# Storing the output of a strip convolution in the layout it has on chip

### What does this kernel compute?

```python
# layer 0: attention over channels, 6 heads of 16, of q, k, v = depthwise 3x3 of a 1x1 conv
x = x + proj(softmax(norm(q) @ norm(k).T * scale) @ v)      # q, k, v from _gn(x)
# layer 1: a depthwise 3x3 conv whose weights come from the image's own channel means
xn = _gn(x)
h1 = sigmoid(batchnorm(mean(xn, (2, 3)) @ w1.T))
weight = (h1 @ w2.T + b2).reshape(B, 96, 3, 3)
x = x + depthwise3x3(xn, weight) + bias
```

### What was edited?

The output tensor becomes `(2, 24, 128, 1024)`: half, group, partition, and the four strips' rows of that partition one behind the other. A group is stored by one DMA of 128 runs of 4 KB, by Pool for even groups and by SP for odd ones; before, each of the two stored two channels, a DMA of 128 KB for each, in runs of 1 KB. The edge rows go to a second output, in one DMA, with no wait for the group stores. Six semaphores, by group modulo 6, count the stores instead of one for each queue and tile. The host puts the image together (`image`), outside the measured time.

```diff
-def build(nc, x, ..., out):
+def build(nc, x, ..., out, out_edge):
...
-        y_stored = [[sem(f"y_stored_{who}_{n}") for n in "abc"] for who in ("pool", "sp")]
+        y_stored = [sem(f"y_stored_{n}") for n in range(6)]
...
-        def store_group(eng, g, part):
+        def store_group(eng, g):
 
             eng.wait_ge(y_kept, (g + 1) * (HS // 2))
-            first = g // NG * HS * SR
-            for c in range(part * CG // 2, (part + 1) * CG // 2):
-                eng.dma_start(out[0, g % NG * CG + c, first:first + HS * SR, :].rearrange("(s r) w -> r s w", r=SR),
-                              ys[g % 3][c * SR:(c + 1) * SR, :].rearrange("p (s w) -> p s w", w=W)).then_inc(
-                                  y_stored[part][g % 3], 16)
+            eng.dma_start(out[g // NG, g % NG], ys[g % 3][:, :]).then_inc(y_stored[g % 6], 16)
...
-                    store_group(sp, n, 1)
+                    if n % 2 == 1:
+                        store_group(sp, n)
 
             sp.wait_ge(ye_tap, 2 * (TAPS - 1))
-            for first, last in ((0, EDGE_EARLY), (EDGE_EARLY, NG)):
-                for i in range(3):
-                    for stored in y_stored:
-                        sp.wait_ge(stored[i], len(range(i, NG + last, 3)) * CG // 2 * 16)
-                channels = slice(first * CG, last * CG)
-                for j in range(2):
-                    sp.dma_start(out[0, channels, SR - 1 + j:SR - 1 + j + (EDGE - 1) * SR + 1:SR, :],
-                                 ye[channels, j * EDGE:(j + 1) * EDGE, :]).then_inc(ye_stored, 16)
-            sp.wait_ge(ye_stored, 64)
+            sp.dma_start(out_edge, ye[:, :, :]).then_inc(ye_stored, 16)
+            for i in range(6):
+                sp.wait_ge(y_stored[i], len(range(i, NGH, 6)) * 16)
+            sp.wait_ge(ye_stored, 16)
...
                 if kind == "unit":
                     store_unit(n)
-                else:
-                    store_group(pool, n, 0)
+                elif n % 2 == 0:
+                    store_group(pool, n)
...
                 if g >= 3:
-                    for stored in y_stored:
-                        eng.wait_ge(stored[g % 3], g // 3 * CG // 2 * 16)
+                    eng.wait_ge(y_stored[(g - 3) % 6], ((g - 3) // 6 + 1) * 16)
...
-    out = nc.dram_tensor("out", (1, C, H, W), mybir.dt.float32, kind="ExternalOutput").ap()
-    build(nc, *args, out)
-    return np.concatenate([r["out"] for r in result.results])
+    out = nc.dram_tensor("out", (2, NG, 128, HS * W), mybir.dt.float32, kind="ExternalOutput").ap()
+    out_edge = nc.dram_tensor("out_edge", (C, 2 * EDGE, W), mybir.dt.float32, kind="ExternalOutput").ap()
+    build(nc, *args, out, out_edge)
+    return np.stack([image(r["out"], r["out_edge"]) for r in result.results])
```

More of the change, by code:

```diff
@@ L188 @@
 EDGE_LOAD, EDGE_CENTRE, EDGE_FIRST, EDGE_TAPS = NG + 1, NG + 3, NG + 7, NG + 8
-EDGE_EARLY = NG - 4
 TAP_LAGS = [(LAGS.index((dx, dy)), (1 - dy) * 3 + 1 - dx) for dx, dy in ((0, 0), (0, 1), (1, -1), (1, 0), (1, 1))]
@@ L266, in at, with build @@
     return steps.index(name) + 1
-def build(nc, x, qkv_wT, dw_t, lag_t, dw_rep, dw_v, proj_wT, w1T, bn, w2T, b2, bias, const, out):
+def build(nc, x, qkv_wT, dw_t, lag_t, dw_rep, dw_v, proj_wT, w1T, bn, w2T, b2, bias, const, out, out_edge):
     f32 = mybir.dt.float32
@@ L1535, in _, with image @@
                                          bias=par[:, g % NG, TAPS + 1:NV]).then_inc(y_kept, 1)
+def image(groups, edges):
+    strips = groups.reshape(2, NG, CG, SR, HS, W).transpose(1, 2, 0, 4, 3, 5)
+    rows = np.ascontiguousarray(strips).reshape(C, H, W)
+    for j in range(2):
+        rows[:, SR - 1 + j:SR - 1 + j + (EDGE - 1) * SR + 1:SR] = edges[:, j * EDGE:(j + 1) * EDGE]
+    return rows
 def kernel(x, L0_conv_qkv_w, L0_conv_qkv_dw_w, L0_conv_proj_w, L1_conv_w1, L1_conv_gamma, L1_conv_beta,
```

### Where does the old version spend its time?

The page is one execution under the profiler, slowest core; times in us unless marked ns, Lnnn a source line. Parts: engine busy times, 40 slices in busy tenths (PEclk is TensorE's granted clock), DMA queues, the critical chain, the costliest instruction groups (busy, mean ns, idle before and its releaser), DMA issues.

```text
span 1496.7 us, 15086 instructions; the slowest of 8 cores (1466.2 to 1496.7 us)
## 1 busy us (share of the span) xinstructions
PE 1324.7 (89%) x5691; PEld 996.3 (67%) x5691; DVE 1041.3 (70%) x895; ACT 699.6 (47%) x1271; POOL 141.2 (9%) x268
## 2 busy tenths in 40 slices
PE   6699629999999999999999999998776667898896
PEld 5588517878878878878787788774222344566674
DVE  5477325889898898988989889786454333453496
ACT  4255305565556556566555655411000232455874
POOL 2011010000000000000000000000111111222121
PEclk9799859999999999999999999998877979899998
DMA  9799401432424323333342323196999999999786
GB/s 203 175 248 266 101 15 53 114 99 83 114 64 127 86 83 95 96 106 100 91 106 85 106 64 101 45 256 153 302 309 317 307 265 281 282 228 240 223 239 174
DMA packets 84469, 239.42 MB, mean 160 GB/s; under 512 B 10403, under 2 KB 53196, under 8 KB 68836
## 3 DMA queue, kind: packets, MB, share of 16 engines
q1 hardware_dynamic: 61690, 122.13, 32.1%
q0 software_dynamic: 22480, 113.27, 26.5%
q10 hardware_dynamic: 228, 3.06, 0.6%
HBM read 159.62 MB, written 78.79 MB: 159 GB/s over the span
## 4 chain that ended last, share of the span: by engine, by line
PE 80%; DMA 12%; issue 4%; DVE 2%; SPq 1%; ACT 0%; POOL 0%; POOLq 0%; ACTq 0%; DVEq 0%
PE banks L758 43%; PE banks L978 14%; PE banks L774 7%; PE banks L933 5%; PE banks L743 5%; DMA dw_all<-in_dw_rep 3%; DMA lag_x_b<-in_x 2%; DMA v_in<-v 2%; DMA v_x<-v 2%; DMA x<-v_x 1%; DMA x<-x_in 1%; PE banks L834 1%; DMA v_sum_a<-in_x 1%; PE banks L724 1%; DMA lag_x_a<-in_x 1%
## 5 line engine op out<-in xcount | busy, mean ns | idle before, releaser
L758 PE MATMUL banks<-x_moving,x_turned 128*128 128x480 f32 x3072 | 791.4, 406 | 2.7 <-ACT x_turned L1333 2.7
L758 PEld LDWEIGHTS banks<-x_moving,x_turned 128*128 128x128 f32 x3072 | 576.2, 191 | 152.7 <-issue 64.9
L1036 DVE SCALAR_TENSOR_TENSOR v_sum_a<-v_rows_a,v_dw,v_sum_a 96x2048 f32<-96x2048 f32 (+1 forms) x136 | 304.2, 2237 | 38.5 <-ACT v_sum_a L1404 35.0
L1036 DVE SCALAR_TENSOR_TENSOR v_sum_b<-v_rows_b,v_dw,v_sum_b 96x2048 f32<-96x2048 f32 x128 | 300.4, 2347 | 36.3 <-ACT v_sum_b L1404 33.1
L1347 ACT ACTIVATE x_turned_raw<-banks 128x192 f32<-128x192 f32 (+1 forms) x187 | 71.2, 381 | 196.2 <-PE banks L743 196.2
L933 PE MATMUL banks<-v_in,out_w 96*96 96x512 f32 x216 | 116.7, 693 | 19.7 <-DMA v_in<-v 18.2
L774 PE MATMUL banks<-v_x,w_fold 96*96 96x512 f32 x256 | 131.8, 596 | 0.0
L1023 DVE TENSOR_TENSOR x_turned<-x_turned_raw,x_turned 128x1152 fp32r<-128x1152 f32 x64 | 86.5, 1352 | 62.3 <-ACT x_turned L1333 62.0
L1347 ACT ACTIVATE x_turned_raw<-banks,constants 128x192 f32<-128x192 f32 x122 | 50.7, 415 | 121.0 <-PE banks L743 120.6
L1208 DVE TENSOR_TENSOR x_in<-banks,x_in 96x1024 f32<-96x1024 f32 x54 | 64.8, 1217 | 51.4 <-PE banks L933 51.4
L933 PEld LDWEIGHTS banks<-v_in,out_w 96*96 96x96 f32 x216 | 39.2, 188 | 86.4 <-issue 55.5
(11 more groups left out here) (243 smaller groups left out, 1330.1 us busy)
## 6 DMA issues: line engine op xcount, KB each, us to landing
v_x<-in_x POOLq DMA_DIRECT2D x48, 768.0 KB, 8.6
x_in<-in_x SPq DMA_DIRECT2D x27, 768.0 KB, 17.7
v_in<-v SPq DMA_DIRECT2D x27, 768.0 KB, 20.8
x<-x_in POOLq DMA_DIRECT2D x27, 768.0 KB, 13.7
lag_x_a<-in_x SPq DMA_DIRECT2D x67, 192.0 KB, 3.9
lag_x_b<-in_x SPq DMA_DIRECT2D x67, 192.0 KB, 4.4
v<-v_sum_b POOLq DMA_DIRECT2D x16, 768.0 KB, 4.8
v<-v_sum_a POOLq DMA_DIRECT2D x15, 768.0 KB, 4.8
```

The lines of the kernel that those rows point to most:

```text
L758: ins = nc.tensor.matmul(bank(k)[:, 0:LAGN], xt[:, slot, start:start + 128], xm[:, first:first + 5, p * C:(p + 1) * C], start=(r == 0 and ...
L1036: nc.vector.scalar_tensor_tensor(o, vb[u % 2][:, dy:dy + rows, dx:dx + W], v_dw[:, t:t + 1], o, ALU.mult, ALU.add).then_inc(v_tap, 1)
```

### What were the times without the change?

| what | value |
|---|---|
| time, median of 3 runs | 1490.16 us (1483.93 to 1496.27) |
| span of the profiled execution, slowest of 8 cores | 1496.7 us |
| span of the fastest core in it | 1466.2 us |
| PE busy | 1324.7 us (89%) |
| VectorE, ScalarE, Pool busy | 1041.3, 699.6, 141.2 us |
| DMA | 84469 packets, 239.42 MB; under 2 KB 53196 |
| HBM read, written | 159.62 MB, 78.79 MB |

### Faster or slower?

The kernel needs nearly the same time, 0.44% less.

The changed kernel took 1484.01 us (median of 18 runs) against 1489.31 us for the kernel before in the same series. The ratio is 0.9956 with a 95% interval of 0.9938 to 0.9974, which is 6.6 us less (3.9 to 9.2). A second series gave 0.9954 (0.9930 to 0.9978). It is a small gain, clear of noise.

A forecast was written before the change was run, and what follows sets the result against it. Full DMA engines bind first, PE from about 1290 us, then the store drain. 5 us at the end plus 4 to 5 us from small runs and earlier loads: 1480.5 us from 1490.16, 8 in 10 between 1467 and 1490.

The forecast's parts named there:

- The cause given for the tail: Program's end: edge rows wait for the stores they overwrite; without that wait the end comes at 1491.4 instead of 1496.4, 5 us less.
- the length of the new end: After the last group's store: 1.87 MB of group and edges at 282 GB/s takes 6.6 us, behind 0.8 us of issue.
- Small runs in the stage with full DMA engines: From 1183 to 1290 us SP stores 3.3 MB: 13 us at 250 GB/s, 10 us at 325; small runs cost about 3 us.
- loads that go out earlier: SP waits only for every second group's end, so its loads go earlier, into full engines; small runs' 3 us become perhaps 5.
- The way to the slower side: A group's 512 KB in one queue delays the next group's loads; PE waits 1 us more in 24 groups: 1510 us; slower 0.05.

### Why was the prediction right and wrong?

The time was forecast at 1480.5 us from 1490.16, 9.7 us less, and within 1% as the likeliest case. It came out 6.6 us less by the ratio. Direction and range were right. The grounds were right only in part.

**The main cause.** What can be located is the tail, the end of the program behind the last matmul: from the start of ScalarE's last copy to the end of the span it took 12.4 us before and 9.1 us after, on the mean of the eight cores. That is 3.3 us, about half of the gain. The forecast said 5 us; on the even cores, of which the profiled core was one, it is 4.3 us, on the odd ones 2.3 us. It came about because the last group goes out in one store instead of four, by SP alone: the edge rows, which end the program, are issued sooner and have nothing of Pool's (GpSimd's) beside or behind them. The table has each kernel that was run, in us after the start of ScalarE's last copy, on the mean of the cores; DRAIN is the instruction with which GpSimd closes its program:

| kernel | edge rows first issued | SP has seen all land | Pool's DRAIN ends | span ends |
|---|---|---|---|---|
| before | 1.7 | 12.0 | 11.6 | 12.4 |
| before, edge rows freed of their wait | 1.5 | 10.4 | 13.5 | 13.7 |
| before, last group's four stores all by SP | 2.7 | 10.4 | 4.2 | 10.8 |
| changed, edge rows waiting as before | 1.3 | 9.1 | 0.6 | 9.5 |
| changed, stores in runs of 1 KB | 1.1 | 9.0 | 1.4 | 9.4 |
| changed | 1.1 | 8.7 | 0.6 | 9.1 |
| changed, last group by Pool | -0.6 | 8.4 | 9.3 | 9.5 |

In the four rows in which SP stores the whole last group, 8.0 to 8.2 us pass from the first issue of edge rows to the span's end, whatever their packets and whether they wait or not. What differs there is when they are issued.

**The cause given for the tail was wrong.** The forecast gave the whole saving to the wait of the edge rows for the stores that they overwrite. With that wait taken away alone, and all else as before, the tail grew from 12.4 to 13.7 us and the time was 1.0015 of that before (0.9988 to 1.0041). The data landed 1.7 us sooner, as the forecast wanted, but Pool's closing DRAIN, which it left out, then ended the program 3.1 us behind that. With the wait put back into the changed kernel the tail was 9.5 us instead of 9.1 us. So the wait is worth 0.4 us once the rest is changed. What the forecast had nearly right is the length of the new end: 7.4 us from the issue of the last group's store to the end of the span, where 8.4 us were measured. The steps from 12.4 to 9.1 us:
- Pool's share in the last group costs 1.7 us. With the last group's four stores all given to SP, in the otherwise unchanged kernel, the tail was 10.8 us. The last of Pool's 128 KB stores landed 7.6 us after its issue on the even cores and 5.8 to 5.9 us on the odd ones, beside 1.1 MB of edge rows, while the last edge rows waited for it; SP's landed in 2.0 to 2.6 us. Pool's DRAIN ends 3.4 us after its last landing, 0.8 us before the end of the kernel before.
- One store in place of four brings SP to the edge rows after 0.6 us instead of 2.0 us. The tail fell by another 1.3 us, to 9.5 us. The groups' runs of 4 KB and the edge rows' own output also came in that step; they are not what did it, since from the first issue of edge rows to the end it took 8.0 us without them and 8.2 us with them.
- The wait and the two stages of the edge rows are the last 0.4 us.

Who stores the last group matters less once it is one store. With all else changed and the last group stored by Pool in one DMA, the tail was 9.5 us, though that store took 6.8 to 7.8 us to land: the DRAIN ended 1.0 us behind it instead of 3.4 us, and SP, free of the last group, issued the edge rows 1.7 us earlier.

**Small runs in the stage with full DMA engines** (about 1150 to 1290 us). The forecast priced runs of 1 KB by comparing SP's queue (250 GB/s at full share, short packets) with Pool's (325 GB/s, longer ones), for 3 us, and made it 4 to 5 us for loads that go out earlier, from no row. Its 3 us counted about 25 stores of SP where core 4 has 20, and it said that each queue's issues for a group halve, where they fell to a quarter. After the change SP's packets were almost twice as long and its queue moved 260 GB/s; PE was busy for 67.8 us from 1150 to 1250 us against 67.6, at 283 against 282 GB/s. The difference between the two queues was not one of packet length. In the kernel before itself, from 1250 to 1350 us on all cores, SP's queue took 58 ns for a packet of 1 KB, which is 280 GB/s over 16 engines, and 263 ns for one of 4 KB, 250 GB/s; the short ones are stores and the long ones loads, so this compares them only roughly. From 1170 to 1290 us a core moved 296 GB/s before and 300 GB/s after, on the mean. The Trainium skill, page "DMA: Bandwidth & Descriptors", section "Specifications", says that transfers reach line rate from 512 B up; the traces agree, with 4% between mean packets of 2.3 and 4.2 KB in one queue. With the groups stored in one DMA each but in runs of 1 KB the tail was 9.4 us, 0.3 us above that with 4 KB.

**The way to the slower side** was that one large store in a queue holds back the loads behind it, 1 us for each of 24 groups. Nothing of it is seen: from the first copy that ScalarE makes for a group to its last, the mean of the cores is 302.4 us before and 299.7 us in the changed kernel. The 2.7 us are no gain shown: with the stores as before, it was 298.7 us with the edge rows freed and 300.2 us with the last group given to SP.

**What stays open.** The metric is the slowest of eight cores. If only the tail's difference, by core parity, is taken off the cores' spans in the 31 runs of the kernel before that were compared, the slowest core comes out 3.4 us lower; measured were 5.4 us in that series (1493.6 to 1488.2, standard errors 0.7 each) and 6.6 us in the first. On the mean span of the cores the change gave 4.2 us (1482.5 to 1478.3, standard errors 0.5 and 0.8), of which the tail is 3.3. So 1 to 3 us were perhaps gained ahead of the tail. The three kernels with runs of 4 KB (the changed one, the same with its edge rows waiting, the same with Pool and SP in each other's turns) lie 0.9, 0.7 and 1.6 us below what their tails give on that mean, the three with runs of 1 KB 0.0 to 1.2 us above. That points to the longer runs, but each of these numbers has an error of about 1 us, and no run here isolates it. So the forecast's 4 to 5 us for the stage ahead of the tail are not shown. That the time fell into the range is in part luck: the tail gave 3.3 us for another reason than the one named, and the rest is not located.

### What carries over to other kernels?

Before a wait at the end of a program is removed, look at what will then run beside what: the same bytes freed earlier can hold back the transfer that really ends last. Let the last stores come from one queue, in few large DMAs, with the engine that lands late under contention out of them where there are several, and read the block's closing instructions of every engine, since one of them can end the span after all data has landed. A difference in GB/s between two queues is not a price for the packet length; compare one queue at two lengths.

### What was not expected of the hardware?

- Pool's stores land late beside large transfers of SP's queue: the last 128 KB store took up to 7.6 us in the kernel before, 8.2 to 9.0 us with the edges freed, against 2.0 to 2.8 us for SP's; a 512 KB store took 6.8 to 7.8 us against 2.9 to 3.3 us by SP, which was issued ahead of the edge rows. The Trainium skill, page "DMA: Bandwidth & Descriptors", section "SWDGE vs HWDGE vs iDMA", says that DMAs issued from GpSimd and those from SP feed different internal queues of each DMA engine, between which it goes in turn. With the edges freed SP's packets of the edge rows are 14 KB long in the trace and Pool's at most 4 KB, so turns of one packet each would give Pool the smaller part. But in the kernel before the edge rows go in packets of 1 KB, and Pool's last store is as late, so packet length alone does not explain it. Nor is the queue separated from the order: Pool's late store is always the one issued last, beside or behind the edge rows, and no kernel here lets SP store a group behind them.
- GpSimd's closing DRAIN lasted from 4.0 us (changed kernel) to 12.5 us (edges freed) and put the end of the span up to 3.4 us behind SP's last wait. Where two stores of 128 KB were its last it ended 3.4 us after the last landing in two kernels, and 4.0 to 4.4 us after in the one whose last group SP stored; behind one store of 512 KB it was 1.0 to 1.2 us, in four kernels.
- The tail differs with the parity of the core: 13.3 us on even and 11.5 us on odd cores before, 8.9 and 9.2 us after. Before, that is the landing of Pool's last store, 7.6 us on even and 5.8 to 5.9 us on odd cores.
- GpSimd's queue carried rows of 1 KB in packets of 4 KB, SP's one row in a packet.
